# One transformer layer on eight cores: the planner gets other operation times, and GpSimd's start is reordered

### What does this kernel compute?

```python
h = layernorm(x) * (1 + ca) + sa
q, k, v = heads(h @ Wq.T), heads(h @ Wk.T), heads(h @ Wv.T)
q, k = rope(q), rope(k)
p = softmax(q @ k.T * hd ** -0.5 + causal_mask)
x = x + ga * ((p @ v) @ Wo.T)
h = layernorm(x) * (1 + cb) + sb
y = layernorm(h) * ln_scale + ln_bias
y = y @ attn_w.T + attn_b + h
y = gelu(y @ w1[e] + b1[e]) @ w2[e] + b2[e]      # e fixed by the token's position
x = x + gb * gelu(y @ next_w.T + next_b)
```

### What does the change do?

Three things change. The operation times in the planner's tables are other numbers, and a new function adds a correction for some operations (`extra`). The weights of the urgency rule and the table `STAGE` are other numbers too. And POOL's start is written in another order: the first deviations come before the read of the places and before the cast of `sel`; the zeros of `q_all` come after the third chunk's deviations rather than the second's; the masks, the ones in `v_all` and the places are taken after the second cast of angles. No operation is added or removed on any engine.

```diff
-PE_NS = {"turn": 1100, "qk": 4250, "angles": 450, "values": 450, "v": 2550, "mod_rows": 2200, "mod_columns": 1500,
-         "unit": 290, "score": 450, "spin": 600, "norm": 600}
+PE_NS = {"turn": 900, "qk": 3500, "angles": 350, "values": 440, "v": 1750, "mod_rows": 3500, "mod_columns": 3500,
+         "unit": 330, "score": 345, "spin": 600, "norm": 600}
...
-STAGE = {"normalise": (10, 2), "modulate": (10, 4), "take_qk": (10, -4), "high": (10, -2), "take_v": (5, 49.8),
+STAGE = {"normalise": (10, 44.9), "modulate": (10, -37.1), "take_qk": (10, -37.1), "high": (10, 35.8), "take_v": (5, 19.3),
...
+def extra(kind, i):
+
+    if kind == "unit" and UNITS[i][1] == 0:
+        return 350 if UNITS[i][4] == "first" else 80
+    if kind == "score" and STEPS[i][6]:
+        return 420 - STEPS[i][5]
+    if kind == "values" and STEPS[i][5]:
+        return -150
+    if kind == "exp" and STEPS[i][5]:
+        return -430
+    return 0
...
-        free[engine] = t + l.ns
+        ns = l.ns + extra(kind, i)
+        free[engine] = t + ns
         begun[kind, i] = t
-        end[kind, i] = t + l.ns + LAG[engine]
+        end[kind, i] = t + ns + LAG[engine]
...
             nc.gpsimd.memset(ones[:, :], 1.0).then_inc(set_done, 1)
-            pool.wait_ge(places_in, 16)
-            place = [pool.value_load(place_s[0:1, f:f + 1], min_val=0, max_val=BLOCK) for f in range(FLEX)]
+            nc.gpsimd.memset(cs_f[:, :], 0.0).then_inc(cs_zero, 1)
             pool.wait_ge(set_done, 2)
-            nc.gpsimd.memset(cs_f[:, :], 0.0).then_inc(cs_zero, 1)
-            pool.wait_ge(sel_in, 16)
-            nc.gpsimd.tensor_copy(sel_r[:, :], sel_f[:, :]).then_inc(sel_cut, 1)
             for kind, i, _, _ in ORDER["POOL"]:
                 if kind == "rstd":
                     inverse_std(i)
+                    if i == 2:
+                        nc.gpsimd.memset(q_all[:, :, :, :].bitcast(F32), 0.0).then_inc(zeros_set, 1)
+                elif kind == "cs_cut":
+                    if i == 0:
+                        pool.wait_ge(sel_in, 16)
+                        nc.gpsimd.tensor_copy(sel_r[:, :], sel_f[:, :]).then_inc(sel_cut, 1)
+                    cut_angles(i)
                     if i == 1:
-                        nc.gpsimd.memset(q_all[:, :, :, :].bitcast(F32), 0.0).then_inc(zeros_set, 1)
                         pool.wait_ge(masks_in, 16)
                         nc.gpsimd.tensor_copy(masks_r[:, :, :, :], masks_f[:, :, :, :]).then_inc(masks_cut, 1)
                         nc.gpsimd.memset(v_all[:, :, :, :, HD:VW].rearrange("p o g j d -> p (o g j) d"), 1.0).then_inc(vone_set, 1)
-                        pool.wait_ge(masks_cut, 1)
-                elif kind == "cs_cut":
-                    cut_angles(i)
+                        pool.wait_ge(places_in, 16)
+                        place = [pool.value_load(place_s[0:1, f:f + 1], min_val=0, max_val=BLOCK) for f in range(FLEX)]
```

More of the change, by code:

```diff
@@ L96 @@
          for g in range(QUADS) for kc in range(CHUNKS)}
-PE_NS = {"turn": 1100, "qk": 4250, "angles": 450, "values": 450, "v": 2550, "mod_rows": 2200, "mod_columns": 1500,
-         "unit": 290, "score": 450, "spin": 600, "norm": 600}
-ACT_NS = {"normalise": 2400, "modulate": 1400, "take_qk": 1050, "high": 1080, "take_v": 600, "take_mod": 1080,
-          "exp": 1040, "rows": 600, "out": 400}
-DVE_NS = {"moments": 2250, "turned": 2300, "rotate": 1300, "cut": 1300, "most": 1250, "nm": 900, "normed": 800,
+PE_NS = {"turn": 900, "qk": 3500, "angles": 350, "values": 440, "v": 1750, "mod_rows": 3500, "mod_columns": 3500,
+         "unit": 330, "score": 345, "spin": 600, "norm": 600}
+ACT_NS = {"normalise": 2050, "modulate": 1350, "take_qk": 1030, "high": 1060, "take_v": 600, "take_mod": 1030,
+          "exp": 1040, "rows": 580, "out": 400}
+DVE_NS = {"moments": 2150, "turned": 2440, "rotate": 1500, "cut": 1230, "most": 1230, "nm": 900, "normed": 700,
           "mod_col": 300}
-POOL_NS = {"rstd": 1500, "cs_cut": 800, "flex": 4200, "nm_cut": 700, "flex_rows": 1800, "add": 900}
-DMA_NS = {"x": 2200, "cs": 500, "store": 2300, "load": 1700, "q_load": 3000, "spread": 300, "flex_spread": 300,
+POOL_NS = {"rstd": 1800, "cs_cut": 870, "flex": 2500, "nm_cut": 450, "flex_rows": 1600, "add": 730}
+DMA_NS = {"x": 2200, "cs": 400, "store": 2000, "load": 1500, "q_load": 3000, "spread": 300, "flex_spread": 300,
           "late": 4500, "late_own": 300, "experts": 17000}
 LAG = {"PE": 220, "ACT": 180, "DVE": 150, "POOL": 200, "DMA": 2600}
-UNIT_STAGE, MOST_STAGE = 5.7, 4.9
-UNIT_MOST, SCORE_MOST, UNIT_BIAS = 608, 300, 0.47
-SWITCH, NEAR = 200, 215
-VALUES_FROM, VALUES_MORE, VALUES_STAY = 2.74, 0.35, 0.93
+UNIT_STAGE, MOST_STAGE = 34.77, 42.063
+UNIT_MOST, SCORE_MOST, UNIT_BIAS = 538, 1950, 0.575
+SWITCH, NEAR = 110, 321
+VALUES_FROM, VALUES_MORE, VALUES_STAY = 3.204, 0.326, 0.392
 MODES = {"unit": "rows", "score": "rows", "values": "columns", "angles": "angles"}
@@ L204 @@
 ENGINES = ("PE", "ACT", "DVE", "POOL", "DMA")
-STAGE = {"normalise": (10, 2), "modulate": (10, 4), "take_qk": (10, -4), "high": (10, -2), "take_v": (5, 49.8),
-         "moments": (10, 13.9), "turned": (10, -8), "rotate": (10, -8), "cut": (10, -8), "rstd": (10, 0), "cs_cut": (10, 0),
-         "turn": (10, 0), "qk": (10, -4), "angles": (10, -1), "v": (5, 51.8), "mod_rows": (0, 45)}
+STAGE = {"normalise": (10, 44.9), "modulate": (10, -37.1), "take_qk": (10, -37.1), "high": (10, 35.8), "take_v": (5, 19.3),
+         "moments": (10, 5.6), "turned": (10, 46.4), "rotate": (10, 50.7), "cut": (10, -4.3), "rstd": (10, 8.1), "cs_cut": (10, 4.2),
+         "turn": (10, -28.8), "qk": (10, -46.3), "angles": (10, -13.1), "v": (5, 28.9), "mod_rows": (0, 65.7)}
 SOON = ("nm", "normed", "rows", "out", "spin", "norm", "mod_columns", "mod_col", "nm_cut", "flex_rows")
+def extra(kind, i):
[8 more added lines that the diff above has]
+    return 0
 def plan():
```

### What did one profiled run look like?

How to read it: one execution, slowest core, us unless ns; L and a number is a source line. 1 busy time by engine, 2 the same in 40 slices (tenths; PEclk the granted TensorE clock), 3 DMA queues, 4 the chain that set the end, 5 groups by cost and what they waited for, 6 DMA issues and landing times. The chain is left out here.

```text
span 421.9 us, 6947 instructions; the slowest of 8 cores (413.7 to 421.9 us)
## 1 busy us (share of the span) xinstructions
PE 344.2 (82%) x2744; PEld 207.9 (49%) x2744; DVE 236.7 (56%) x329; ACT 208.2 (49%) x276; POOL 69.8 (17%) x129
## 2 busy tenths in 40 slices
PE   0387795699798539999999898999989999649994
PEld 0343353564454318544365444655444654438883
DVE  2303992695978658578878787785880000271014
ACT  1263545018523201456756766667678999223401
POOL 0461402400200026500023000230002101140000
PEclk9999699699999955579999998999998999968999
DMA  6587589713550674022211221222202900300001
GB/s 191 143 111 200 159 177 194 220 57 109 164 158 14 188 167 66 2 75 75 65 46 54 76 63 51 56 69 76 76 3 67 344 2 2 102 11 2 0 2 50
DMA packets 24011, 38.87 MB, mean 92 GB/s; under 512 B 3974, under 2 KB 12998, under 8 KB 23978
## 3 DMA queue, kind: packets, MB, share of 16 engines
q1 hardware_dynamic: 21338, 35.80, 31.9%
q10 hardware_dynamic: 2640, 2.62, 2.1%
HBM read 27.66 MB, written 9.96 MB: 89 GB/s over the span
## 5 line engine op out<-in xcount | busy, mean ns | idle before, releaser
L829 ACT ACTIVATE prob<-banks 128x1024 f32<-128x1024 f32 (+1 forms) x136 | 129.2, 1009 | 53.8 <-PE banks L714 36.8
L929 DVE TENSOR_REDUCE mx<-banks 128x2 f32<-128x1024 f32 (+1 forms) x112 | 129.7, 1199 | 33.8 <-PE banks L668 27.1
L734 PE MATMUL banks<-prob,v_all 128*17 128x256 f32 (+1 forms) x1088 | 80.4, 401 | 0.6 <-ACT raw L849 0.6
L668 PE MATMUL banks<-k_all,q_all 48*128 48x512 f32 (+3 forms) x192 | 43.7, 469 | 13.5 <-DMA k_all<-keys_scratch 6.9
L714 PE MATMUL banks<-q_all,k_all 52*128 52x256 f32 (+1 forms) x320 | 39.1, 329 | 1.5 <-DVE mx L929 0.8
L668 PE MATMUL banks<-k_all,q_flex 48*128 48x512 f32 (+1 forms) x128 | 27.8, 451 | 14.6 <-DMA k_all<-keys_scratch 9.3
L734 PEld LDWEIGHTS banks<-prob,v_all 128*17 128x17 f32 x1088 | 23.3, 99 | 29.3 <-issue 14.3
L1044 POOL TENSOR_TENSOR acc<-acc,raw 128x256 f32 x16 | 11.7, 730 | 150.5 <-ACT raw L849 150.5
L668 PEld LDWEIGHTS banks<-k_all,q_all 48*128 48x128 f32 x192 | 20.7, 216 | 32.1 <-issue 11.0
L714 PEld LDWEIGHTS banks<-q_all,k_all 52*128 52x128 f32 x320 | 26.6, 201 | 18.9 <-DVE mx L929 6.9
L632 PE MATMUL banks<-w_v,hT 128*128 128x256 f32 x128 | 32.6, 399 | 0.7 <-ACT v_all L815 0.7
(11 more groups left out here) (107 smaller groups left out, 369.9 us busy)
## 6 DMA issues: line engine op xcount, KB each, us to landing
k_all<-keys_scratch SPq DMA_DIRECT2D x64, 128.0 KB, 2.5
keys_scratch<-high SPq DMA_DIRECT2D x8, 512.0 KB, 4.0
keys_scratch<-low SPq DMA_DIRECT2D x8, 512.0 KB, 4.2
k_all<-keys_scratch SPq DMA_DIRECT2D x64, 64.0 KB, 2.5
w_f<-in_w SPq DMA_DIRECT2D x4, 1024.0 KB, 10.8
xs<-in_x ACTq DMA_DIRECT2D x5, 512.0 KB, 12.6
xs<-in_x SPq DMA_DIRECT2D x4, 512.0 KB, 6.0
w_late<-in_wmod SPq DMA_DIRECT2D x1, 1024.0 KB, 18.3
```

What stands on the lines that cost most here:

```text
L668: mm = nc.tensor.matmul(to[:, r, columns], q_of[rows, q_at:q_at + P], k_all[rows, k % KRING, b, keys], start=True, stop=True)
L734: mm = nc.tensor.matmul(sums()[32 * j:32 * j + VW, q0:BLOCK], v_all[:, kc * TILES + tile, g, j, :], prob[:, s % PROBS, r, b, q0:BLOCK], st ...
L829: nc.scalar.activation(prob[:, s % PROBS, :, :, q0:BLOCK], heads_of(("score", s))[:, :, :, q0:BLOCK], ACT.Exp, scale=float(HD) ** -0.5).th ...
L929: done = nc.vector.tensor_reduce(mx[:, g % 2, slot, t, :, b:b + 1].rearrange("p r o -> p (r o)"), of[:, :, 0:seen], AX_X, ALU.max)
```

### What were the times without the change?

| | us |
|---|---|
| median of 3 runs | 424.48 |
| lowest and highest | 423.42, 424.6 |
| profiled execution | 423.74 |
| its span on core 3, the slowest | 421.9 |
| spans of the other cores | 413.7 to 420.1 |
| PE, PEld busy | 344.2, 207.9 |
| DVE, ACT, POOL busy | 236.7, 208.2, 69.8 |
| granted PE clock, mean of a core | 0.905 to 0.933 |

### What was predicted before the run?

It took the moment of quad 0's shifts (159.93 us) to bound the kernel, since no score runs before its last maximum. 423.74 - 18.3 + 0.9 = 406.3, so 406; own range 401 to 412, whole range 396 to 418.

### What happened to the run time?

The kernel now needs 4.9% less time.

The changed kernel takes 404.78 us (median of 4 runs, 401.48 to 407.69) against 424.54 (423.42 to 424.64): a ratio of 0.951, with a 95% interval from 0.945 to 0.958. That is 19.8 us less; 17.4 were forecast, and the time of 406. The profiled execution is one of 403.81 us, its slowest core is core 1 with a span of 402.0 us; the others span 390.9 to 399.9. Some executions, of every kernel here, are slower and show a lower granted clock on the cores of one die or of both; ratios and intervals leave them out.

The account below looks back on a forecast made before the run.

Parts of the forecast that it names:

- GpSimd's start: From the beginning to the first rotation: chunk 0's shift ends 6.6 us earlier and the whole start moves by 6.6.
- So I keep the distance of 34.51 us: From first rotation to first maximum: length unchanged at 34.51 us, so the first maximum comes at 72.1 instead of 78.66.
- the bound of 3 us: Before the first maximum: up to 3 us more for TensorE's work ahead of unit 0, hidden by a 6.87 us load wait.
- From the first maximum to the shifts: Up to quad 0's shifts: VectorE works 59.8 us and idles 10 instead of 20.5; shifts at 141.9, 18.3 us earlier.
- The last wait, 4.60: End of quad 0: VectorE's 4.60 us wait for the last key load goes, covered by 10 maxima needing no new load.
- The waits of rotations for ScalarE's copy, 5.4: Between first maximum and quad 0's shifts: these 5.4 us of VectorE waits should mostly go, as `qk` stands earlier on TensorE.
- The waits of maxima for TensorE: Between first maximum and quad 0's shifts: these VectorE waits, 3.1 us among them, stay.
- The scores: Behind quad 0's shifts: 15 more changes between rows and columns cost 0.9 us, bounds 0 and 4.5.
- rival A: When the scores begin: the clock stays up, gaining another 7.3 us, to 399; chance 0.20.
- B: Start and projections: half the 6.6 us comes, then only the 4.60 goes, leaving 15.9 us idle; 415.5; chance 0.21.
- C: Up to quad 0's shifts: the idle time moves on and VectorE's 20.5 us grow by the start's saving; 424; chance 0.04.
- D: During the projections: the low clock falls there, making shifts 29.3 us later than forecast; 435.6; chance 0.05.

Follow-up runs that it names:

- start_only: The kernel before with only GpSimd's start written as in the changed kernel; 424.94 us against 427.45, ratio 0.994.
- flex_later: The changed kernel with quad 0's flexible queries moved behind the cast of chunk 4's angles; 412.87 us against 415.03, in a second run 411.04 against 412.66.
- times_only: The changed kernel with the old weights and old `STAGE`, keeping new operation times, `extra` and GpSimd's new start; 436.72 us against 429.6 before, ratio 1.018.
- old_scores: The changed kernel, planned with the old times and weights from quad 0's shifts on; 408.34 us, ratio 0.955 to the kernel before.
- fill: The changed kernel with one extra, unread matmul behind each of units 20 to 36; 403.51 us, ratio 0.944 to the kernel before.
- flex_unitfill: The changed kernel with later flexible queries and one extra matmul behind each of units 20 to 36; 410.12 us against 412.66 for the changed kernel.
- after_again: The changed kernel itself, unedited, run again on the second chip; 415.03 us against 431.56 for the kernel before, ratio 0.962.
- fill_scores: The changed kernel with extra matmuls behind units 20 to 36 and the next three, before the first score and behind the first eight; 424.38 us against 415.03.

### Why was the prediction right, point by point?

The time was right, 406 against 404.78. Two of its steps missed by more than the total did and nearly cancelled, so its closeness is in part luck.

- **GpSimd's start: the requests as worked out, the way from there not.** Shift at 11.6 forecast, 11.79 measured; chunk 3's request 13.8, measured 14.00; first rotation 37.5, measured 35.38 on the profiled core, and 6.9 us earlier over all cores where 6.6 were forecast. But "I move the whole start by 6.6" is not what happened: `start_only` moves the first rotation by 1.9 us and the new lists alone by 1.9. The 6.9 need both: chunk 5's moments gone from in front of the rotation, and chunk 4 there by 33.77. The prediction gave the lists no part in this, so its 6.6 is met by luck. The reads of the places cost nothing that the rows show.
- **"So I keep the distance of 34.51 us": this step failed.** The first maximum was forecast at 72.1 and came at 74.88, in the medians only 0.8 us earlier than before. The text had unit 0 hidden behind the wait for the key load. That wait was no longer last: GpSimd's cast behind the query load was, which I named for `flex` and did not follow to TensorE's angles, and from there through the values and the `turn` that stand in front of unit 0 in the new list. `flex_later` shows it on the cores where the angle table was in; in the medians it gives back 3.4 and 1.3 of the 6.1 us lost between the rotation and the first maximum. On the rest the angle table's load holds the cast. What the work that now stands ahead of unit 0 costs by itself (the bound of 3 us that I took as hidden) no run shows.
- **From the first maximum to the shifts: right in kind, mis-sized.** The last wait, 4.60, went: of the 14 maxima behind the last low part 10 need no new load and cover it. In `times_only`, with none in front of those that need it, it came back as 8.80. The waits of rotations for ScalarE's copy, 5.4, went as well. But of the idle time I kept 10 us, and 4.06 was left on the profiled core. Two terms in it were too large. The waits of the low parts for ScalarE's rounding, 3.8, had no word in the prediction and stayed in its 10; they are gone from the stage. The waits of maxima for TensorE, which I said would stay, fell from 6.3 (12.5 less the 4.60 and the 1.56 before the stage) to 3.9 (1.5 + 0.5 and the rest of 9.6 - 7.7). VectorE's work fell by 2.5 us (61.06 to 58.55) where I had 1.3. By the medians the way from the first maximum to the first shift rows fell from 84.5 to 64.4 us, by 20.1, where 11.7 were forecast. This and the step above nearly cancel: 18.3 forecast at the shifts, 20.9 measured.
- **The scores: as forecast.** 0.9 for 15 more changes; `old_scores` shows no difference. The medians grew by 1.3 us. The profiled core's 198.7 in place of 196.6 has a second low stretch of the clock, from 236 to 250, where the other cores have at most some 7 us at 0.50 between 172 and 330; the order doesn't explain it.
- **The clock: 0.50 at the first scores, as forecast; rival A did not come.** On the profiled core it was low to 169 us, so for more than the first 20 us, on two cores for 9 and 10. Rival A hung the low clock on TensorE's wait of 6.60 us, and that was a misreading. On core 7 of the kernel before the clock is at 0.50 from 144 on, while the long wait, 6.04 us there, begins only at 146.7:

```profile
144.00:146.00 2.00, 1.54 (x8) 0.78 (x8) 1.50 (x3) 0.00 (x0) 0.00 (x0) 0.50 0.93 258
```

```profile
152.75 1.65 PE L668 MATMUL banks<-k_all,q_flex 48*128 48x512 f32 x6 [6.04 <-DMA k_all<-keys_scratch]
```

All eight cores have it down by 148. The reason given against A, idle time while VectorE takes 14 maxima, brings the clock down early, as `fill` shows, but `fill` keeps it up there and it falls at the first scores all the same. A's price of 0.33 us a microsecond fits: from the first shift rows to the fourth it is 149.0 and 150.8 us on the two cores with the short low stretch and 153.8 to 158.0 on the five whose clock came back between 165 and 170. Its 7.3 us were not had by any run here; the nearest is `flex_unitfill`, with 187.0 us of scores against 191.0.
- **Rivals B, C and D did not come as a whole.** The idle time did not move on, and the clock was at 1.00 from 80 to 120 us on every core of the profiled execution. B's half on the start is near to what `start_only` shows for the start alone (1.9 of 6.6 us). D's path is open, at a smaller price: in `after_again`, the cores at 0.81 from 80 to 120 us lose 7.5 us ahead of the shift rows.

### What carries over to other kernels?

When lists are planned anew, look first at what stands behind the last thing that everything waits for. Here 10 maxima that need no new load, in place of 4, covered a store and a load of 9 us, and with none the wait was 8.80 us. Follow a gained step through every list that it crosses; here 6.9 us at the first rotation shrank to 0.8, in part because one cast stood behind one load in another engine's list. Fewer waits on one engine also leave another without slack: where the new lists keep TensorE busy throughout, its granted clock shows in the time. And a planner's better operation times are no gain without its weights: with the old weights they made the kernel 1.8% slower.

### What did the runs show of the hardware?

**GpSimd is slowed by VectorE.** In the changed kernel the deviations of chunk 7 took 68.27 + 0.20 - 64.80 = 3.67 us; chunk 0's took 1.89 (from 9.90 to 11.79). The first of their four operations has 1.32 us at 64.80 (in the fence on the first maximum) for the 0.24 of chunk 0 at 9.90. VectorE was at a subtraction of two SBUF tensors then, from 64.80 for 1.23 us, and idle at 9.90. The Trainium skill, "SBUF — State Buffer", section "Who interferes with whom", has a VectorE operation with both inputs in SBUF contend with GpSimd's reads. The trace agrees, with 1.32 us beside such an operation and 0.24 without. These 1.8 us stood in the chain to the first maximum, and no run here took them away.

**The clock stayed low on a busy engine.** On core 6 of the changed kernel it was at 0.50 from 150 to 160 us, while TensorE ran scores, units and values for 9.84 of the 10 us, and rose only after that; with the small filling it fell at the first scores, behind 20 us of nearly unbroken work (10.00 and 9.66 of 10).

**A granted clock of 0.81 can hold for long.** In `fill_scores` core 2 has it in every 2 us from 110 to 176, with TensorE busy 64.00 of the 65 us from 110 to 175. So it is not always a mix in time of 1.00 and 0.50, as the section on the profile before has it. In the changed kernel it costs 7.5 us between the first maximum and the first shift rows (71.9 against 64.4).
